# Two input buffers used in turn by the batches, and normalization spread over six steps

### Which function is being tuned?

```python
def layer(x):                       # x: 8, 32, 32, 768
    y = group_norm(x, groups=32)    # mean and variance per image and group of 24 channels
    q = y @ wq.T + bq
    k = (y @ wk.T + bk) * 64 ** -0.5
    v = y @ wv.T + bv
    lepe = depthwise_conv_5x5(v) + lepe_b
    qr, kr = theta_shift(q), theta_shift(k)       # t * cos + rotate_every_two(t) * sin
    attn = softmax(qr @ kr.T + mask)              # 12 heads, 1024 x 1024 each
    return x + (attn @ v + lepe) @ wo.T + bo
```

### What does the change do?

There are two x buffers, one for even and one for odd batches; the loop runs over pairs of batches. The next x is loaded as a whole in step one, in slots four and five, and the statistics are taken from it in steps one to three. Step four ("norm") computes averages, scale and shift, and scales and splits tiles 0 and 1. Step five ("split") scales tiles 2 to 5; it splits tiles 2 and 3 in slots 1 to 4 and tiles 4 and 5 in slot 18. The last step projects from its first slot on, with its last 18 products behind the slots. The averages leave out the blocks that have no common group. To make room, `kq_hi` and `kq_lo` now lie in the memory of `kq_swap`, the inverse is written where the attended values go, and the scaled tiles go to `x_res` and `out_sb`. The stores of the output are issued by ScalarE instead of GpSimd, and those of the split weights by SyncE. Ahead of the last wait of the output stage, TensorE multiplies the first five tiles of two output blocks.

```diff
-SHARE_LAST = (0,) * LATE + (6,) * 12
+SHARE_LAST = (9, 9, 9, 9, 9, 9, 4, 4, 4, 6, 2, 2, 2, 5, 2, 2, 1, 2, 0)
+HIGH_AT = {("norm", 18): (0, 1), ("split", 1): (2,), ("split", 3): (3,), ("split", 18): (4, 5)}
+LOW_AT = {("norm", 18): (0, 1), ("split", 2): (2,), ("split", 4): (3,), ("split", 18): (4, 5)}
...
-        self.xraw = sb("xraw", [P, NT, L], FP32)
+        self.x = [sb(f"x{n}", [P, NT, L], FP32) for n in range(2)]
...
         for m in range(3):
-            for k in range(3):
+            near = [k for k in range(3) if abs(k - m) < 2]
+            for k in near:
...
+        kq_split = kq_swap[:].bitcast(fp16).rearrange("p n (r l) -> p n r l", r=2)
+        kq_hi, kq_lo = kq_split[:, :, 0, :], kq_split[:, :, 1, :]
...
+        g.tmp = [x_res[:].rearrange("p a n -> p (a n)"), out_sb[:].rearrange("p a n -> p (a n)")]
...
-            with eng.Fori(0, B) as b:
-                step(b * NT, b, 0, 1, True, False)
-                with eng.Fori(1, NT - 1) as j:
-                    step(b * NT + j, b, j, j + 1, False, False)
-                step(b * NT + (NT - 1), b, NT - 1, 0, False, True)
-                after(b)
+            with eng.Fori(0, B // 2) as pair:
+                for par in range(2):
+                    b = pair * 2 + par
+                    step(b * NT, b, 0, 1, "first", par)
+                    with eng.Fori(1, NT - 3) as j:
+                        step(b * NT + j, b, j, j + 1, "", par)
+                    for j, kind in ((NT - 3, "norm"), (NT - 2, "split"), (NT - 1, "last")):
+                        step(b * NT + j, b, j, (j + 1) % NT, kind, par)
+                    after(b)
...
# SyncE, in a step
-                    if last and i in (3, 4):
-                        sp.wait_ge(s_proj, t * 6 + 6)
-                        g.load(sp, xt, b + 1, i - 3)
+                    if first and i in (4, 5):
+                        sp.wait_ge(s_proj, t * 6 + 6)
+                        g.load(sp, xt, b + 1, i - 4, 1 - par)
...
# GpSimd, in a step
+                if kind == "split":
+                    for c in (2, 3):
+                        g.apply(pool, b + 1, c, 1 - par)
...
-                    if last and k == 2:
-                        for c in range(NT):
-                            g.apply(pool, b + 1, c)
+                    if kind in ("norm", "split") and k in (10, 11):
+                        g.apply(pool, b + 1, (0 if kind == "norm" else 4) + k - 10, 1 - par)
...
# TensorE
                     if i == 0:
...
-                        pe.wait_ge(s_oev, b * 2 * NT + FREE)
+                        if first:
+                            pe.wait_ge(s_oev, b * 2 * NT - 2 + FREE_OEV)
...
                         pe.wait_ge(s_att, t * NG + g + FREE)
+                        if kind == "norm" and g == 0:
+                            pe.wait_ge(shared.aff_ok, b + 2)
...
-                    if i == 1 and last:
-                        pe.wait_ge(s_pev, t * 6 + 6)
-                        g.average(pe, b + 1, 0)
-                    if i == 2 and last:
-                        g.average(pe, b + 1, 1)
-                    if i == late:
+                    if kind == "norm" and i in (2, 4):
+                        if i == 2:
+                            pe.wait_ge(s_att, t * NG + FREE)
+                        g.average(pe, b + 1, i // 2 - 1)
+                    if i == 0:
...
-                    if last and late <= i < late + 3:
-                        pe.wait_ge(g.xlo_ok, (b + 1) * NT + 2 * (i - late + 1))
...
+                pe.wait_ge(s_otlo, b * NT + (NT - 1) + FREE)
+                for a in range(2):
+                    outputs(a, 0, NT - 1)
+                turn_values(b * NT + NT, False)
+                pe.wait_ge(s_otlo, b * NT + NT + FREE)
...
# VectorE, in a step
+                    if kind == "norm":
+                        if i == 0:
+                            shared.aggregate(dve, b + 1)
+                        if i == 3:
+                            shared.deviations(dve, b + 1)
+                        if i == 5:
+                            shared.scale_shift(dve, b + 1)
...
+                    if kind == "" and i in (17, 18):
+                        shared.stats(dve, j * 2 + (i - 18), 1 - par)
+                    for c in LOW_AT.get((kind, i), ()):
+                        shared.low(dve, b + 1, c, 1 - par)
```

More of the change, by code:

```diff
@@ L48 @@
 FREE = 1
+FREE_OEV = 3
 UNITS = 18
@@ L52, with group_ends @@
 SHARE = (9, 9, 9, 9, 9, 9, 6, 6, 6, 9, 5, 4, 4, 6, 0, 0, 4, 4, 0)
-SHARE_LAST = (0,) * LATE + (6,) * 12
-GROUP_END = {sum(SHARE[:i + 1]) // UNITS - 1: i for i in range(SLOTS) if SHARE[i] and sum(SHARE[:i + 1]) % UNITS == 0}
+SHARE_LAST = (9, 9, 9, 9, 9, 9, 4, 4, 4, 6, 2, 2, 2, 5, 2, 2, 1, 2, 0)
+def group_ends(share):
+    done = [sum(share[:i + 1]) for i in range(SLOTS)]
+    return {done[i] // UNITS - 1: i for i in range(SLOTS) if share[i] and done[i] % UNITS == 0}
+HIGH_AT = {("norm", 18): (0, 1), ("split", 1): (2,), ("split", 3): (3,), ("split", 18): (4, 5)}
+LOW_AT = {("norm", 18): (0, 1), ("split", 2): (2,), ("split", 4): (3,), ("split", 18): (4, 5)}
 INVERSE_AT = {9: 0, 13: 1, 17: 2, 19: 3}
-GROUP_END_LAST = {a: LATE + 3 * a + 2 for a in range(4)}
 COL_LB, COL_K, COL_Q, COL_V, COL_O, NCOL = TAPS, TAPS + 1, TAPS + 2, TAPS + 3, TAPS + 4, TAPS + 5
@@ L255, in _ @@
                 sp.dma_start(dst, src).then_inc(g.s_const, 16)
+            for j in range(NT):
+                sp.wait_ge(w_lo, j + 1)
+                sp.dma_start(w_scr[j], wsplit[:, j]).then_inc(w_out, 16)
+                if j < 2:
+                    sp.dma_start(w_scr[NT + j], wsplit[:, j]).then_inc(w_out, 16)
+            sp.wait_ge(w_out, 16 * (NT + 2))
         @block.gpsimd
         def _(pool):
-            for j in range(NT):
-                if j == 2:
-                    for c in range(NT):
[L262 to L267, removed]
+            for c in range(NT):
+                g.apply(pool, 0, c, 0)
         @block.scalar
@@ L311, in _ @@
             for c in range(NT):
[L312 removed]
+                g.low(dve, 0, c, 0)
             for j in range(2, NT):
@@ L407, in main @@
         s_store = [sem(f"s_store{n}") for n in range(2)]
-        s_gate = [sem(f"s_gate{n}") for n in range(2)]
-        s_stored = sem("s_stored")
+        s_gate = sem("s_gate")
         NCONST = 6
@@ L428, in swap @@
             def swap(p, n):
+                if not (isinstance(p, int) and p == 0):
+                    sp.wait_ge(s_kstack, p * 128)
+                    sp.sem_inc(s_gate, 1)
+                    sp.wait_ge(s_qstack, p * 64)
+                    sp.sem_inc(s_gate, 1)
                 sp.wait_ge(s_pev, p * 6 + (2 * n + 2))
@@ L460, in _, with step @@
             stack_q(0)
-            def step(t, b, j, jn, first, last):
-                x_tile = lambda buf: buf[:].rearrange("p a n -> p (a n)")
+            def step(t, b, j, jn, kind, par):
+                first, last = kind == "first", kind == "last"
                 for i in range(NQ):
@@ L467, in step @@
                     sp.dma_start(mask_sb[:, i % NMASK, :], mask[j * 2 + i % 2, i // 2]).then_inc(s_mask[i % NMASK], 16)
[L468 to L476, removed]
+                    if first and i in (4, 5):
+                        sp.wait_ge(s_proj, t * 6 + 6)
+                        g.load(sp, xt, b + 1, i - 4, 1 - par)
+                    if kind == "norm" and i == 1:
+                        sp.wait_ge(s_kstack, t * 128 + 128)
+                        sp.sem_inc(s_gate, 1)
+                        sp.wait_ge(s_qstack, t * 64 + 64)
                         g.load_gavg(sp, gavg_in)
-                    if last and i in (3, 4):
-                        sp.wait_ge(s_proj, t * 6 + 6)
-                        g.load(sp, xt, b + 1, i - 3)
                     if i == 3:
@@ L483, in step @@
                         sp.dma_start(w_sb[:, 2], w_scr[jn, :, 2]).then_inc(s_wv, 16)
-                    if i == (14 if last else 5):
+                    if i == 5:
+                        if kind == "norm":
+                            sp.wait_ge(g.var_ok, b + 2)
+                            sp.sem_inc(s_gate, 1)
                         swap(t + 1, 0)
-                    if i == 10 and not last:
+                    if i == (11 if last else 10):
                         swap(t + 1, 1)
@@ L528, in step @@
                 for k in range(1, POOL_TAPS + 1):
-                    if last and k == 2:
-                        for c in range(NT):
-                            g.apply(pool, b + 1, c)
+                    if kind == "norm" and k == 10:
+                        pool.wait_ge(s_res, b * 2 * NT + FREE)
+                        for n in range(2):
+                            pool.wait_ge(s_store[n], b * 16 * NT + FREE)
+                    if kind in ("norm", "split") and k in (10, 11):
+                        g.apply(pool, b + 1, (0 if kind == "norm" else 4) + k - 10, 1 - par)
                     for n in range(2):
```

(94 more changed lines are left out.)

126 lines of the change are left out of this document (53 added, 73 removed).

### Where does the old version spend its time?

One profiled execution on the slowest core, in us unless ns is written; L12 is line 12 of the kernel. 1 busy time (PEld: TensorE's weight loads), 2 busy tenths in 40 slices (PEclk: granted clock), 3 DMA queues, 4 the chain that ended last, 5 costly groups with the idle time before them and its releaser, 6 DMA issues.

```text
span 4105.0 us, 75237 instructions
## 1 busy us (share of the span) xinstructions
PE 3901.3 (95%) x24632; PEld 2266.3 (55%) x24632; DVE 3161.7 (77%) x3300; ACT 2958.1 (72%) x3947; POOL 2320.9 (57%) x972
## 2 busy tenths in 40 slices
PE   3999999999999999999999999999999999999998
PEld 1555545555455554555555564555555555455554
DVE  4788848888488884988758886688857888488883
ACT  3787848888487874888757876688756878478783
POOL 2565636666365663666645655466644666456563
PEclk9999999999999999999999999999999999999999
DMA  7655545555455545555455554555635555455553
GB/s 272 195 173 188 183 138 192 170 179 191 148 177 184 178 159 179 171 179 178 160 178 188 178 188 139 176 180 178 205 121 187 182 169 201 134 183 173 189 181 111
DMA packets 223008, 721.89 MB, mean 176 GB/s; under 512 B 31168, under 2 KB 31424, under 8 KB 218560
## 3 DMA queue, kind: packets, MB, share of 16 engines
q1 hardware_dynamic: 213952, 684.41, 51.1%
q0 software_dynamic: 8832, 34.61, 2.1%
HBM read 555.84 MB, written 34.60 MB: 144 GB/s over the span
## 4 chain that ended last, share of the span: by engine, by line
PE 65%; issue 13%; ACT 7%; POOL 5%; DVE 5%; SPq 2%; DMA 2%; DVEq 1%; ACTq 0%; POOLq 0%
PE pj L704 20%; PE pv L757 11%; PE ps L739 11%; PE pt L747 10%; PE ps L813 9%; POOL dw_all L544 4%; DVE ps L914 2%; ACT prob L643 2%; DMA mask_sb<-mask_in 2%; ACT p_turned L610 2%; ACT tap L624 1%; SPq L438 1%; PE pv L765 1%; PE pj L161 1%; DVE dw L880 1%
## 5 line engine op out<-in xcount | busy, mean ns | idle before, releaser
L544 POOL TENSOR_TENSOR dw_all<-dw_all,tap 128x1024 f32<-128x1024 f32 x576 | 1519.5, 2638 | 774.6 <-ACT tap L624 752.7
L704 PE MATMUL pj<-xraw,w_sb 128*128 128x512 f16 x5292 | 1277.1, 381 | 63.9 <-DMA w_sb<-w_scr 40.4
L914 DVE CUSTOM_DVE_ANT_0 ps<-ps,mask_sb 128x1024 f32<-128x1024 f32 x768 | 941.2, 1226 | 395.2 <-PE ps L739 290.0
L880 DVE SCALAR_TENSOR_TENSOR dw<-v_pad,dw_cols,dw 128x1024 f32<-128x1024 f32 x480 | 1082.2, 2254 | 3.1
L643 ACT ACTIVATE prob<-ps,neg_max 128x1024 f32<-128x1024 f32 x768 | 856.1, 1115 | 204.6 <-DVE neg_max L914 195.5
L610 ACT ACTIVATE p_turned<-pt 128x1024 f32<-128x1024 f32 x768 | 787.1, 1025 | 272.9 <-PE pt L747 272.2
L704 PEld LDWEIGHTS pj<-xraw,w_sb 128*128 128x128 f16 x5292 | 486.4, 98 | 658.9 <-issue 154.2
L747 PE MATMUL pt<-ident,prob 128*128 128x128 f32 x6144 | 813.9, 276 | 20.8 <-ACT p_turned L610 20.8
L747 PEld LDWEIGHTS pt<-ident,prob 128*128 128x128 f32 x6144 | 721.8, 143 | 200.3 <-issue 83.6
L624 ACT ACTIVATE tap<-v_pad,dw_cols 128x1024 f32<-128x1024 f32 x672 | 788.2, 1174 | 22.2 <-POOL dw_all L544 21.2
L757 PE MATMUL pv<-p_turned,v_nat 128*64 128x256 f32 x6144 | 776.7, 390 | 28.6 <-ACT p_turned L610 28.6
(11 more groups left out here) (70 smaller groups left out, 2823.9 us busy)
## 6 DMA issues: line engine op xcount, KB each, us to landing
mask_sb<-mask_in SPq DMA_DIRECT2D x768, 512.0 KB, 3.3
kq_swap<-kq SPq DMA_DIRECT2D x196, 256.0 KB, 2.4
w_sb<-w_scr SPq DMA_DIRECT2D x50, 768.0 KB, 4.5
xraw<-xt_in SPq DMA_DIRECT2D x18, 1536.0 KB, 8.3
k_hihi<-kq_hi SPq DMA_DIRECT2D x196, 128.0 KB, 2.3
k_lolo<-kq_lo SPq DMA_DIRECT2D x196, 128.0 KB, 2.4
x_res<-xt_in SPq DMA_DIRECT2D x96, 256.0 KB, 2.9
out_t<-out_sb POOLq DMA_DIRECT2D x96, 256.0 KB, 3.0
```

The costliest lines, as they stand in the source:

```text
L544: nc.gpsimd.tensor_tensor(dw_all[:], tap[:, 0] if k == 1 else dw_all[:], dw[:] if k == DW_AT else tap[:, n % 2], ALU.add).then_inc(s_add, 1)
L704: mm = nc.tensor.matmul(pj[:], w_sb[:, n, k, s, :], xn[:, k, m, h * HALF:(h + 1) * HALF], start=(y == 0), stop=(y == PER - 1))
L880: ins = nc.vector.scalar_tensor_tensor(image, src, dw_cols[:, w:w + 1], image, ALU.mult, ALU.add)
L914: nc.vector.tensor_tensor_reduce(out=ps[:, i % 2].rearrange("p a n -> p (a n)"), in0=ps[:, i % 2].rearrange("p a n -> p (a n)"), in1=mask_ ...
```

### How long did it take before?

| | |
|---|---|
| Time, median of 3 runs | 4108.62 us (4104.38 to 4114.01) |
| The profiled execution | 4106.67 us, span 4105.0 us |
| Busy, share of the span | TensorE 95%, VectorE 77%, ScalarE 72%, GpSimd 57% |
| Mean granted TensorE clock | 0.983 |
| Chain that ended last | TensorE 65%, issue 13%, ScalarE 7%, GpSimd 5%, VectorE 5% |
| Mask tiles, from issue to landing | 512 KB, median 3.3 us, 768 of them |
| Half of an x (three tiles) | 1536 KB, median 8.3 us, 18 of them |
| Second batch's steps one to six and the outputs | 72.5, 71.1, 71.1, 71.1, 71.2, 92.0 and 46.8 us |

### What did the forecast say?

TensorE was taken to bound the kernel (busy 70.6 of 71.1 us in a middle step); 19.5 - 6 - 1.5 - 2.5 - 0.6 = 8.9 us per batch, times 8 = 71 us, gave 4037 us, range 3985 to 4080.

### Did it help?

The edit saved 2.5% of the run time.

The kernel after takes 4005.4 us (4003.06 to 4010.27, four runs), the one before 4106.5 us in the same comparison (4104.14 to 4114.01): ratio 0.975, 95% interval 0.9738 to 0.9763. That is 101 us less; the spans of the two profiled executions, 4105.0 and 4005.2 us, differ by 99.8 us. The forecast was 4037 us, 71 us less.

The account below looks back on a forecast made before the run.

Parts of the forecast that it names:

- the hand-over from the outputs: Between the output stage and step one: scores no longer wait for the last output copy, returning 1.5 us per batch.
- Step six: Last step of a batch: projections spread as in a middle step, 92.0 us becoming 72.5, a gain of 19.5.
- Step four: Fourth step: averages about 4 us, plus the wait on average, root, scale or a lower-clock spell; 6 us lost in all.
- Step five: Fifth step: four more splits on VectorE and ScalarE and four scalings on GpSimd, 1.5 us lost per batch.
- Step one: First step: 3 MB of x instead of 1 MB delays masks by some 5.5 us, of which 4 are counted.
- Steps two and three: Two middle steps, each with one more tile of statistics, costing 0.3 us each per batch.

### Why was the prediction right in sign and range, and 32 us short?

The forecast was 4037 us (3985 to 4080), 71 us less than before. Measured were 4005.4 us against 4106.5 us, ratio 0.975 (0.9738 to 0.9763), 101 us less.

**Main cause of the gain.** The next x is ready before step six, so TensorE can fill that step's first seven slots with projections. With the early x kept, but the projections of step six put back behind slot 7, the kernel took 4089.45 us instead of 4005.4: 84 of the 101 us were gone, and 77.0 us of it lay in step six. Taking the chain of averages, scale and splits out of step six saves about as much there (81.4 us in eight batches) as it costs in steps four and five (80.5 us after the change). The 20 us that were left of the gain in that run come mainly from the hand-over from the outputs to step one, and from the end of the kernel (13.9 and 9.2 us there).

**Step six: right.** Forecast 19.5 us a batch, measured 19.8 (736.5 to 578.1 us in eight batches).

**Step four: size right, reason wrong in part.** Forecast 6 us: about 4 for the two averages, the rest for the wait on average, root and scale or for a spell at the lower clock. Measured 6.5 us. The averages take 1.65 us each, not 2, and nothing waits for the scale. The 4 us did not follow from what was read, 3.0 and 3.8 us for nine products each: seven ninths of these are 5.3 us. They were read at a granted clock of 0.69 and 0.50, and the averages now run at 1.00. The rest arises at the other end of the step: TensorE waits 3.3 us for attended values of VectorE, and in five of the eight batches its next 32 products take 5.2 to 5.4 us instead of 3.67 (granted clock 0.73 in the second batch). With GpSimd's scaling of x cut to 64 columns the wait was gone and the step took 73.6 instead of 77.6 us.

**Step five: the term was mis-sized.** Forecast 1.5 us, measured 3.6. The same wait (2.9 us) occurs here, with the slower products behind it in four of the eight batches. I had counted the added work of each engine by its length and not asked what it would run beside. The two scalings delay GpSimd's adds of taps; these then fall on VectorE's last taps, which take 8.18 us for three in step four (8.03 us in step five), where three took 3.91 us with GpSimd idle; and the attended values stand behind them in VectorE's queue. The Trainium skill, on the page "SBUF — State Buffer", section "Who interferes with whom", says that a VectorE instruction with two inputs in SBUF contends with a GpSimd instruction that reads SBUF, and that the later one blocks until the first is done. The trace agrees: the taps read an image and a running sum from SBUF, the two that started with one of GpSimd's adds (2.4 us) took 3.4 us each, and the one that did not took 1.28 us. With GpSimd's scaling cut, one of three started beside an add, and the three took 5.22 us.

**Step one: this step of the prediction failed.** I charged 4 us for 2 MB more of x and gave back 1.5 us for the hand-over from the outputs, 2.5 us lost in all. Measured, step one and the outputs before it gain 1.2 us a batch. That a mask behind x lands late was right (5.5 us, and VectorE waits 8.1 us in the step). That this costs time was wrong: TensorE is busy for 70.66 of 72.0 us regardless, and with only an eighth of x loaded the kernel took 4008.78 us (a single run), no less. I had read a wait of VectorE as a wait of the kernel. The gain at the hand-over from the outputs depends on whether the loop goes round there, with a jump back to its start. Where it does (at every second batch now), outputs and step one take 116.4 to 116.7 us, and elsewhere 111.8 to 113.0; to either 6.5 us have to be added to compare with 120.7 to 123.7 us before. So it is the batches without the jump that gain. Before, TensorE stood idle for 19.8 us in all ahead of the first scores, at seven hand-overs; after, it waits 8.6 us in all, at the three with a jump, where ScalarE stands idle for 4.7 to 5.4 us first. How much of this is the jump, and how much the scores that no longer wait for the last output copy, no run separates.

**Steps two and three: nothing.** Forecast 0.6 us lost for two tiles of statistics; 0.3 us gained.

**The end: missed.** It gained 9.2 us once. Putting the stores back on GpSimd lengthened it by 1.7 us only, and the kernel took 4002.68 us. The rest lies in the drain that closes GpSimd's queue: 7.9 us in the kernel before, 0.6 us with the stores put back. Why it was so long is open.

**The sum.** Forecast 19.5 - 6 - 1.5 - 2.5 - 0.6 = 8.9 us a batch. Measured 19.8 - 6.5 - 3.6 + 1.2 + 0.3 = 11.2 us a batch, or 90 us, and 9.6 us at start and end. The two misses in the batch partly cancel, which is luck: 2.1 us too little charged in step five, and 3.7 us too much in step one. The end, for which the forecast had no term, is another 9 of the 32 us.

### What carries over to other kernels?

Where the bounding engine owes its fullness to work for the next stage that it slips between its own, find the stage in which that work isn't ready, and make its inputs ready a stage sooner; the preparation itself cost about as much in its new place as in the old one here (80.5 against 81.4 us in eight batches), and the gain is the slots that it opens. Before charging a late transfer to the kernel, see whether the bounding engine waits for it, or only an engine with time to spare. And when work is added to GpSimd, look for the VectorE instructions that it or its delayed followers will run beside, and for what stands behind them in VectorE's queue.

### What did the runs show of the hardware?

- Loads of 3 MB in one step, with the queues moving 347 GB/s from 600 to 610 us, came with masks that landed after 5.5 us (median 3.5 us in the whole kernel) and cost no time: outputs and steps one and two took 1489.4 us in eight batches, and 1489.5 us in a run with an eighth of the loads.
- A tap of VectorE on 128 x 1024 took 1.28 us with GpSimd idle and 3.4 us where it started with one of GpSimd's adds (2.4 us). Three in a row took 3.91 us with none like that, 8.18 us with two, and 5.22 us with one that started in the middle of an add and took 2.6 us.
- After waits of 2.8 to 3.3 us the next 32 products took 5.2 to 5.4 us in nine steps, with the granted clock at 0.73 in the one looked at, and 3.67 us in seven, as after a wait of 0.3 us. The wait alone does not tell which.
- The drain that closes GpSimd's queue was the last record of length in the kernel before and took 7.9 us. In the kernel after it ended 53 us before the span did; with the stores back on GpSimd it took 0.6 us.
- Cutting GpSimd's scaling from 1024 to 64 columns shortened it from 2.2 us to only 1.4 us where it ran beside VectorE's work:

```profile
857.75 1.44 POOL L214 TENSOR_SCALAR x_res<-x,rstd,shift 128x64 f32<-128x64 f32 x1
...
879.09 0.39 POOL L214 TENSOR_SCALAR out_sb<-x,rstd,shift 128x64 f32<-128x64 f32 x1
```

The first of these two ran beside a tap of VectorE, the second beside a copy out of PSUM (0.39 us).
